# Hybrid attention, scan and feed-forward kernel: another split of the 16 hidden units, and the pile added before VectorE's last two sums

**Trace summary.** The page is one execution under the profiler, slowest core; times in us unless marked ns, Lnnn a source line. Parts: engine busy times, 40 slices in busy tenths (PEclk is TensorE's granted clock), DMA queues, the critical chain, the costliest instruction groups (busy, mean ns, idle before and its releaser), DMA issues. The chain is left out here.

```text
span 536.8 us, 7142 instructions; the slowest of 8 cores (530.9 to 536.8 us)
## 1 busy us (share of the span) xinstructions
PE 442.2 (82%) x2308; PEld 182.9 (34%) x2308; DVE 436.8 (81%) x526; ACT 365.2 (68%) x711; POOL 246.8 (46%) x244
## 2 busy tenths in 40 slices
PE   2934888999999999998868888696978869878786
PEld 2510221222222222225434334353443435434353
DVE  4558988798889988336775988999989999999865
ACT  1310076778877877991425998999999998887152
POOL 3060100000310300000420489999999999999541
PEclk9975699899999999999997998799979889999999
DMA  8558375303203000000000584241340440000002
GB/s 192 140 166 201 124 170 128 78 4 80 63 22 79 4 25 10 14 21 0 0 0 10 82 187 99 73 95 34 78 99 1 100 98 1 1 2 0 1 0 78
DMA packets 31465, 34.33 MB, mean 64 GB/s; under 512 B 8196, under 2 KB 21749, under 8 KB 31429
## 3 DMA queue, kind: packets, MB, share of 16 engines
q1 hardware_dynamic: 31429, 33.89, 26.8%
HBM read 23.96 MB, written 7.50 MB: 59 GB/s over the span
## 5 line engine op out<-in xcount | busy, mean ns | idle before, releaser
L518 DVE TENSOR_REDUCE attn_maxima<-attn_p 128x1 f32<-128x1024 f32 x128 | 150.0, 1217 | 27.1 <-PE attn_p L685 25.1
L604 ACT ACTIVATE attn_probs<-attn_p 128x512 f32<-128x512 f32 x256 | 132.4, 625 | 32.1 <-PE attn_p L697 17.9
L1168 POOL TENSOR_TENSOR scan_hc<-scan_h,scan_cq 128x512 f32<-128x512 f32 x102 | 128.2, 1281 | 7.1 <-DMA scan_cq<-c_rows 4.5
L1572 PE MATMUL scan_in<-const_ident,scan_inT 128*128 128x128 f32 x512 | 84.4, 296 | 36.5 <-DVE scan_h L1249 33.2
L1406 ACT ACTIVATE scan_decay<-scan_dtq,const_a 128x512 f32<-128x512 f32 x120 | 86.1, 717 | 11.3 <-DVE scan_h L1249 10.6
L1572 PEld LDWEIGHTS scan_in<-const_ident,scan_inT 128*128 128x128 f32 x512 | 59.8, 149 | 94.1 <-DVE scan_h L1249 63.5
L1249 DVE TENSOR_TENSOR_SCAN scan_h<-scan_decay,scan_carry,scan_in 128x512 f32<-128x512 f32 x64 | 77.5, 1261 | 0.0
L1249 DVE TENSOR_TENSOR_SCAN scan_h<-scan_decay,scan_in 128x512 f32<-128x512 f32 x64 | 74.8, 1204 | 3.1 <-PE scan_in L1572 2.8
L711 PE MATMUL attn_p<-attn_probs,attn_v 128*32 128x512 f32 x512 | 69.1, 612 | 0.9 <-ACT attn_probs L604 0.8
L683 PE MATMUL attn_p<-attn_k,attn_q_lo 64*128 64x512 bf16 x128 | 53.4, 419 | 19.1 <-DMA attn_k<-qk_parts 10.5
L1394 ACT ACTIVATE scan_inT<-scan_dtxT,scan_bT 128x256 f32<-128x256 f32 (+1 forms) x152 | 66.5, 459 | 3.1 <-PE scan_in L1572 2.7
(11 more groups left out here) (188 smaller groups left out, 576.4 us busy)
## 6 DMA issues: line engine op xcount, KB each, us to landing
scan_dtq<-dt_rows SPq DMA_DIRECT2D x32, 256.0 KB, 5.0
qk_parts<-attn_parts SPq DMA_DIRECT2D x16, 256.0 KB
attn_q_lo<-qk_parts SPq DMA_DIRECT2D x24, 128.0 KB, 3.1
attn_q_hi<-qk_parts SPq DMA_DIRECT2D x24, 128.0 KB, 3.5
attn_k<-qk_parts SPq DMA_DIRECT2D x24, 128.0 KB, 5.8
dt_rows<-scan_dt SPq DMA_DIRECT2D x8, 256.0 KB, 2.4
scan_cq<-c_rows SPq DMA_DIRECT2D x8, 192.0 KB, 7.1
const_x<-x SPq DMA_DIRECT2D x2, 512.0 KB, 5.2
```

The lines of the kernel that those rows point to most:

```text
L518: nc.vector.tensor_reduce(maxima[i][:, c:c + 1], psM[m % 2][:, :], AX.X, ALU.max, negate=True)\
L604: nc.scalar.activation(probs[s % 2][:, h, :], psT[BANK[GH * s + h]], ACT.Exp, scale=SCALE)\
L1168: nc.gpsimd.tensor_tensor(hc[n % NHC][:, :], h[:, n % NH, :], cq[:, quad_of(n), span_of(chunk_of(n))], ALU.mult).then_inc(pool_weighed, 1)
L1572: tr = nc.tensor.transpose(bank(psI, n % NI)[:, t * P:(t + 1) * P], inT[:, m % 2, t, member, :, :].rearrange("p s c -> p (s c)"), const.id ...
```

**Starting point.**

| | us |
|---|---|
| median of 3 runs | 542.25 |
| all three runs | 542.25, 575.82, 539.43 |
| profiled execution, its time | 538.6 |
| span of its slowest core (core 3) | 536.8 |
| spans of the eight cores | 530.9 to 536.8 |
| busy over the span: PE, DVE, ACT, POOL | 442.2, 436.8, 365.2, 246.8 |
| busy from 517.80 to 529.70 (11.90): PE, DVE, ACT, POOL | 8.54, 9.75, 8.64, 6.03 |

**Task.**

```python
def _L0_ffn_ref(x, Win, bin_, W1, b1, W2, b2, Wout, bout):   # M = 64, INNER = 16
    s = jnp.einsum('btd,dm->btm', x, Win) + bin_
    h = jax.nn.relu(s[..., None] * W1 + b1)
    g = jnp.einsum('btmh,mh->btm', h, W2) + b2
    out = jnp.einsum('btm,md->btd', g, Wout) + bout
    return out

x = x + attn_a(layernorm(x))
x = x + _L0_ffn_ref(_layernorm(x), ...)
x = x + attn_b(layernorm(x))
x = x + _L0_ffn_ref(_layernorm(x), ...)
```

**Modification.** ScalarE makes units 0 to 11. VectorE makes 12 and 13 only and sums units 1, 3, 5, 7, 9, 10 and 11. TensorE weighs units 0, 2, 4, 6 and 8 with diagonals, of which GpSimd builds one more in the attention stage. The pile still has nine items, in a new order. VectorE adds it to g ahead of its sixth and seventh sums, and not behind the seventh; the wait counts shift by one from there on.

```diff
-DVE_SUMS, PE_WEIGHS = (1, 2, 4, 5, 7, 8, 10), (0, 3, 6, 9)
-DVE_MAKES, POOL_MAKES = (11, 12, 13), (14, 15)
-PILE = (0, 11, 3, 14, 12, 6, 13, 15, 9)
+DVE_SUMS, PE_WEIGHS = (1, 3, 5, 7, 9, 10, 11), (0, 2, 4, 6, 8)
+DVE_MAKES, POOL_MAKES = (12, 13), (14, 15)
+PILE = (0, 12, 2, 14, 13, 4, 6, 15, 8)
+PILE_AT = 5
@@
                 if n == 0:
                     ins = nc.vector.tensor_scalar(g[:, :], terms, weight, const.cols[:, 1, :], ALU.mult, ALU.add)
                 else:
-                    dve.wait_ge(summed, n)
+                    dve.wait_ge(summed, n + (n >= PILE_AT))
                     ins = nc.vector.scalar_tensor_tensor(g[:, :], terms, weight, g[:, :], ALU.mult, ALU.add)
                 ins.then_inc(summed, 1)
 
             for n in range(len(DVE_SUMS)):
                 if n % 2 == 0 and n // 2 < len(DVE_MAKES):
                     make_unit(nc.vector, dve, DVE_MAKES, n // 2)
+                if n == PILE_AT:
+                    dve.wait_ge(summed, n)
+                    dve.wait_ge(piled, len(PILE))
+                    nc.vector.tensor_tensor(g[:, :], g[:, :], psG, ALU.add).then_inc(summed, 1)
                 add_unit(n)
-            dve.wait_ge(summed, len(DVE_SUMS))
-            dve.wait_ge(piled, len(PILE))
-            nc.vector.tensor_tensor(g[:, :], g[:, :], psG, ALU.add).then_inc(summed, 1)
```

**After the run.** New time over old: 1.0058, so slower.

With the change the kernel took 545.83 us against 542.52 us before it (medians of 20 runs each). The ratio is 1.0058, with a 95% interval of 1.0033 to 1.0084: about 3.1 us slower, 1.8 to 4.6 us. The forecast was 543.5 us, in a range of 539 to 548 us.

The account below looks back on a forecast made before the run. Each feed-forward block's end was taken as set by the last pile item, VectorE's add and the output products: -0.4 + 1.6, about +1.2 us, +2.4 us for two, against undisturbed runs near 539 to 542 us; expected 543.5 us, range 539 to 548.

Parts of the forecast that it names:

- That the add and two sums behind the pile would cost 1.6 us more than the add: End of each feed-forward block: two sums at 0.82 us each, formerly run while the pile was finished, now follow the add.
- That the pile would end 0.4 us earlier: TensorE's pile in each feed-forward block: last of nine items starts near 527.4, ends near 528.4, 0.4 us earlier than before.
- Unit 13 was late as forecast: VectorE makes unit 13 (1.43 us) only after its second sum ends near 522.3; ready near 523.7, five pile items still to come.
- The blocks' sum: Both feed-forward blocks: -0.4 + 1.6, about +1.2 us net per block, +2.4 us for two, or 0.4%.
- That ScalarE's waits for a buffer would stay hidden: ScalarE may wait for items 4 and 6 before writing units 8 and 10 to their buffers; hidden behind the pile.
- That ScalarE's one more unit and VectorE's one unit fewer would matter little by themselves: Feed-forward split: VectorE loses one made unit (0.54 + 0.89 us), ScalarE gains one (0.72 us) with over 2 us to spare.
- The strongest way to a faster kernel, a pile hidden under ScalarE's last units: Pile ends a microsecond or more earlier; unit 11 and one sum end each block 1.5 us earlier; 539 us, no separate chance.

**Why the prediction was nearly right in its sum, and where its steps missed.**

The forecast was 543.5 us, in a range of 539 to 548 us, and the kernel took 545.83 us against 542.52 us before. The main cause of the slowdown is that the changed order puts more of VectorE's work behind TensorE's pile (the nine units that it weighs or takes in ready-made and sums in PSUM) than the new split takes off ahead of it. In a block at full TensorE clock the add of the pile starts 0.72 us earlier, but add and two sums take 2.39 us where the add alone took 0.69 us: 1.70 - 0.72 = 0.98 us per block, measured as 12.77 against 11.79 us from the start of s to the end of g. Two blocks make 1.96 us, 0.36% of the time, inside the measured interval of 0.33 to 0.84% but at its low end. The order is not the whole of it: with the new split and the add put back last, a block is still 0.67 us longer than before, so given this split the early add costs 0.31 us, and given the old one 1.71 us.

- *That the add and two sums behind the pile would cost 1.6 us more than the add.* This held: 1.70 us. With the old split left alone and only the add moved ahead, the block took 13.50 us against 11.79 us; VectorE stood idle for 2.35 us until the pile was done, and then had the two sums still to do.
- *That the pile would end 0.4 us earlier.* The direction and the reason held, the size was off: 0.72 us. Unit 13 was late as forecast (it held TensorE for 0.42 us, and when it was made ahead of VectorE's second sum, g came 0.43 us sooner). But its second step took 0.72 us, where the forecast took the 0.89 us of such a step in the old order, so TensorE could take the unit at 5.71 us after the start of s, 0.14 us sooner than forecast. And the forecast put 0.91 us between the starts of the last five items, the mean of a pair of which one had followed a wait: 3.64 us, where 3.54 us were measured (0.96 us behind the item that had waited, 0.86 us behind the others). The rest of the miss is rounding. The blocks' sum, forecast as 2.4 us, came out as 1.96 us.
- *That ScalarE's waits for a buffer would stay hidden.* They did: ScalarE waited 1.26 us, and with six buffers in place of four it ran straight through and the block still took 12.77 us.
- *That ScalarE's one more unit and VectorE's one unit fewer would matter little by themselves.* The forecast gave ScalarE over 2 us to spare and took the earlier pile as the whole effect of the split. With the new split and the add back behind all sums, the block took 12.46 us, 0.67 us more than before. There VectorE's last three sums set the end, since they need units 9, 10 and 11, and ScalarE, which waits 1.25 us for the pile ahead of unit 8, ends at 10.66 us and not at 8.67 us after the start of s. In the changed kernel these sums are split by the add, which waits for the pile anyway, so this did not decide the forecast's sum; it means that the spare time was not there.
- *The strongest way to a faster kernel, a pile hidden under ScalarE's last units.* It did not come. Even with unit 13 on time the add started at 9.94 us after the start of s, held by TensorE's nine items and by GpSimd's unit 15, and the block took 12.34 us.
- *What the forecast left out: the time outside the two blocks.* The measured change is 3.1 us (1.8 to 4.6 us) and the blocks give 1.96 us. On cores with a mean clock over 0.92, the changed kernel with six buffers for ScalarE in place of four was 3.3 us (standard error 0.6) over the kernel before, and the one with TensorE's idle time ahead of the output products filled 2.7 us (0.3), each with the same 12.77 us blocks; with the old split and only the add moved ahead it was 6.0 us (0.7), where the blocks give 3.4 us. Where the blocks were shorter the rest was small: 1.5 us (0.5) with the new split and the add last, where the blocks give 1.34 us, and 1.4 us (0.3) with unit 13 made earlier, where they give 1.10 us.

One part of the rest comes from TensorE's idle time ahead of the output products. It grew from 0.85 to 2.56 us, since two sums now stand between the pile and g. Behind it the granted clock often fell to 0.50, the 1.2 GHz level, soon after the products had begun. The sixteen products of the second block on core 3 of the kernel before:

```profile
529.70 1.99 PE L947 MATMUL ffn_p<-const_wout,ffn_g 128*128 128x256 f32 x8 [0.85 <-DVE ffn_g L860]
...
531.53 1.89 PE L947 MATMUL y_product<-const_wout,ffn_g 128*128 128x256 f32 x8
```

The same on core 2 of the changed kernel, where the granted clock was 1.00 in the block and 0.50 from 534.6 to 538.0:

```profile
534.27 3.47 PE L949 MATMUL ffn_p<-const_wout,ffn_g 128*128 128x256 f32 x8 [2.56 <-DVE ffn_g L852]
...
537.53 2.15 PE L949 MATMUL y_product<-const_wout,ffn_g 128*128 128x256 f32 x8
```

They take 5.41 us in place of 3.72 us, and VectorE's last addition to x ends 6.19 us behind g in place of 4.50 us. In the profiles such longer products (5.1 to 5.4 us) stand behind 5 of the changed kernel's 10 full-clock blocks, and behind 30 of the 68 full-clock blocks of all kernels in which TensorE idled 2.25 or 2.56 us there. Where it idled 0.85 us, in the kernel before, with a fifth diagonal that nobody reads and with the gap filled by two extra products, they stand behind none of 44. TensorE's longer gap is therefore what brings this; with only the add moved ahead, 13 of 14 full-clock blocks had it. Which of the blocks get it stays open.

Another part is seen between the blocks, where on the cores of the kernel before the granted clock is 0.50 for 3.4 to 6.8 us in the thin work behind the first feed-forward. Where it ends decides how many of the scan's first products run at that level. Core 0 of the kernel before, whose clock rose to 1.00 at 285:

```profile
282.06 3.35 PE L1502 MATMUL scan_y_sum<-xnT,const_x_w 128*128 128x512 f32 x4 [1.63 <-PEq L748]
...
285.25 1.88 PE L1515 MATMUL scan_y_sum<-xnT,const_dt_w 128*128 128x512 f32 x4
...
286.97 1.88 PE L1502 MATMUL y_product<-xnT,const_x_w 128*128 128x512 f32 x4
```

Core 7 of the changed kernel, whose clock was 0.50 from 283 to 290:

```profile
283.73 3.75 PE L1504 MATMUL scan_y_sum<-xnT,const_x_w 128*128 128x512 f32 x4 [1.63 <-PEq L749]
...
287.27 3.13 PE L1517 MATMUL scan_y_sum<-xnT,const_dt_w 128*128 128x512 f32 x4
...
290.24 1.88 PE L1504 MATMUL y_product<-xnT,const_x_w 128*128 128x512 f32 x4
```

From the first product to the third group it is 4.91 us in the one and 6.51 us in the other. Both cases occur in the kernel before (three of its eight cores have the late one), and all fourteen profiled cores with a mean clock over 0.92 and 12.77 us blocks have the late one. Why is open. It is not TensorE's longer gap: with the gap filled to 0.84 us all eight cores had the late case. Nor does it follow the length of the block alone: it came on 5 of 6 such cores with blocks of 12.46 us (new split, add last), on 4 of 8 at 12.34 us (unit 13 earlier) and on 1 of 6 at 13.50 us (only the add moved).

A second thing that the forecast left out is the stretch at a granted clock of 0.81 on six cores of the profile after, on core 0 from about 253 us to about 410 us, between the 1.2 and the 2.4 GHz level. It does not need the change: it begins ahead of the first feed-forward's units, the kernel before with a fifth diagonal that nobody reads shows it too, and on one chip the kernel before had a mean clock under 0.92, the sign of it, in 60 of 104 core readings. But it makes the change dearer. TensorE's pile item takes 1.05 us there and not 0.86 us, the old block grows by 0.6 us, to 12.41 us, and the new one, in which TensorE has less slack, by 1.06 us, to 13.83 us. How much of the measured ratio is due to it stays open, as the clocks of the kernel before's runs in that comparison aren't known. In the changed kernel it weighs: of its 17 executions under 550 us, the eight in which no core had a mean clock under 0.92 have a median of 543.0 us, and the nine others 546.4 us. The forecast of 543.5 us had no term for this stretch, nor for the rest outside the blocks; that its time came near is in part luck.

**What to carry to other kernels.**

Where one engine adds what another has piled up, put that add last in the adder's order, unless the pile is known to end before the adder's remaining inputs: with nothing else changed, two sums placed behind the wait cost 1.71 us per block here. How much it gives back depends on what else ends late: with the new split it was 0.31 us. Count a new split at every engine's last item and not by the units that each makes: the one made unit taken off VectorE moved the add by only 0.72 us, since TensorE's nine items set it. Look at what a longer wait does to the engine that waits: behind TensorE's 2.56 us of idle time its next products often ran at half the clock, for 1.7 us more. And a change that leaves the critical engine less slack costs more when that engine's clock is granted below full, 1.42 in place of 0.98 us here.

**What the hardware showed that was not expected.**

The granted clock has a third value beside 0.50 and 1.00 here: 0.81, held on core 0 of the profile after from about 253 us on, with only short falls below it, for over 100 us. The Trainium skill's page "TensorE: Matmul & The Clock Gate", section "Seeing it yourself", tells of a peak-current limiter that takes a whole die to 13/16 of the clock, 0.81, when a third core of it starts dense matmuls. The value agrees with the traces. The extent does not: cores 4 and 5 had a mean clock of 0.894 and 0.895 in the profile after, and cores 6 and 7 of the same die 0.939 and 0.942, with 1.00 on core 7 throughout its first feed-forward. In each of the 64 recorded executions with a core under a mean clock of 0.92, both cores of a pair (0 and 1, 2 and 3, and so on) were under it.

VectorE's second step of a made unit took 0.49 us when GpSimd was idle, and 0.72 to 0.89 us beside a working GpSimd, for the same 128x512 operation. The Trainium skill's page "SBUF — State Buffer", section "SBUF: two separate sides", says of a VectorE operation in a two-port mode and a GpSimd operation that whichever starts first has the pair of ports that they share for its whole instruction. The slowdown points the same way, but a full block for GpSimd's 2.03 us instruction is not seen; whether this operation is one of those that contend is not shown by a run.
